# A message-passing layer: five gathered blocks from plain fetches of f16 halves of h, and outputs stored from ScalarE's queue five blocks behind

## What was changed

One block more is gathered, so 44 main blocks are left, and the gathered ones are attached to main blocks 12, 20, 26, 32 and 40. h goes to DRAM as the f16 pair `hl` (two times 96 values, as many bytes a row as before), and GpSimd's queue fetches it plainly into a buffer of its own, with no add. TensorE sums the fetched f16 rows with f16 one-hots into 192 columns of PSUM, and the edge rows with f32 one-hots onto the first 96 of them; DVE joins the halves. Edge rows and `dst` of gathered blocks now come through the same ring of three buffers as the others. The one-hots of a gathered block are f16 from DVE and widened on ScalarE. In an attached block its edge sum comes first and the gathered block's after it, and DVE writes the next block's edge one-hots after its last chunk. Outputs are stored from ScalarE's queue, five blocks behind, where SyncE's queue stored them seven behind. Small early tiles share memory that is used later; DVE makes the last three tiles of h; the residual is made in 6 pieces and not 9; key windows are fetched every 12 rows.

```diff
-GATHERED = 4
-ATTACHED = (14, 24, 34, 42)
+GATHERED = 5
+ATTACHED = (12, 20, 26, 32, 40)
-FETCH_EVERY = 25
-FETCH_PER = 3
-STORE_LAG = 7
+FETCH_ROWS = 12
+SOURCES_AT = (12, 20, 26)
+STORE_LAG = 5
+SCALAR_H = 46
-RES_ROWS = 5
+RES_ROWS = 8
...
-        h_dram = nc.dram_tensor("h_rows", [NT * P, C], F32).ap()
+        h_dram = nc.dram_tensor("h_rows", [NT * P, 2 * C], F16).ap()
...
+        RUNS = []
+        for b in range(NM):
+            RUNS.append(b)
+            if b in ATTACHED:
+                RUNS.append(NM + ATTACHED.index(b))
...
@@ GpSimd @@
-                        nc.gpsimd.indirect_dma_start(
-                            out=gathered[k][:, g, t, :], out_offset=None, in_=h_dram,
-                            in_offset=bass.IndirectOffsetOnAxis(ap=gather_src[k][:, g, t:t + 1], axis=0),
-                            compute_op=ALU.add).then_inc(gather_done[k], 16)
+                if r % (GROUPS * GT) == 0:
+                    pool.wait_ge(gather_src_in[j], 16 * GROUPS)
+                    if j == 1:
+                        pool.wait_ge(res_ready, len(RES))
+                    if j >= 2:
+                        pool.wait_ge(edges_done, runs_until(NM + j - 2))
+                nc.gpsimd.indirect_dma_start(
+                    out=gather_rows[k][:, g, t, :], out_offset=None, in_=h_dram,
+                    in_offset=bass.IndirectOffsetOnAxis(ap=gather_src[:, j, g, t:t + 1], axis=0)).then_inc(gather_done[k], 16)
+            fetched = WINS + 2
+            for r in range(GATHERED * GROUPS * GT):
+                if r and r % FETCH_ROWS == 0 and fetched < MPAIRS:
+                    fetch(fetched)
+                    fetched += 1
+                gather_row(r)
...
@@ VectorE @@
+            def rest_of_h():
+                v.wait_ge(norm_ready, 3)
+                for t in range(SCALAR_H, NT):
+                    last = nc.vector.tensor_scalar(h_sb[:, t, :], x_sb[:, t, :], rstd[:, t:t + 1], shift[:, t:t + 1], ALU.mult, ALU.add)
+                chain(last)
+                nc.vector.tensor_scalar(h_sb[:, SCALAR_H:NT, :], h_sb[:, SCALAR_H:NT, :], 0.0, None, ALU.max).then_inc(h_rest, 1)
...
             def gathered_hots(j):
-                relative(gather_dst[k], slice((NM + j) * GROUPS, (NM + j + 1) * GROUPS), 1, gather_rel, j + 2)
-                compare(1).then_inc(gather_hot, 1)
...
+                one_hots(gather_hot16[:, :, :], gather_rel16[:, :, :, :].rearrange("p g t two -> p (g t) two"), iota_z, GROUPS * GT, GROUP).then_inc(gather_narrow, 1)
+            def join_gathered(j):
+                v.wait_ge(edges_done, runs_until(NM + j))
...
+                nc.vector.tensor_reduce(gather_agg[:, :], agg_ps[ATTACHED[j] % 2][:, 2 * C:4 * C].rearrange("p (two c) -> p c two", two=2), AX_X, ALU.add).then_inc(gather_agg_read, 1)
...
-                if 2 <= b < NM - 1:
+                if 1 <= b < NM - 1 and attached(b) is None:
                     edge_hots(b + 1)
...
-                    if b + c == CHUNKS - 1:
+                    if (b == 0 or attached(b) is not None) and c == CHUNKS - 1:
                         edge_hots(b + 1)
...
@@ ScalarE @@
+            def gathered_hots(j):
+                act.wait_ge(gather_narrow, j + 1)
+                if j >= 1:
+                    act.wait_ge(edges_done, runs_until(NM + j - 1))
+                nc.scalar.activation(gather_hot[:, :, :], gather_hot16[:, :, :], ACT.Copy, scale=SCALE).then_inc(gather_wide, 1)
+            def store(b):
+                rows = min(P, N - b * P)
+                act.wait_ge(out_ready, b + 1)
+                nc.scalar.dma_start(out[b * P:b * P + rows, :], ob[b % OBS][0:rows, :]).then_inc(out_stored[b % OBS], 16)
...
+                if b >= STORE_LAG:
+                    store(b - STORE_LAG)
+                if attached(b - STORE_LAG) is not None:
+                    store_gathered(attached(b - STORE_LAG))
...
@@ TensorE @@
+            def sum_gathered_rows(rows, hots, sums):
+                for t in range(GT):
+                    for g in range(GROUPS):
+                        nc.tensor.matmul(sums[GROUP * g:GROUP * (g + 1), :], hots[:, g * GT + t, :], rows[:, g, t, :],
+                                         start=False, stop=False, skip_group_check=True)
...
-                            sum_edges(gathered[k], hot[1], agg_ps[b % 2][:, 2 * C:3 * C], True).then_inc(gather_summed, 1)
...
-                        sum_edges(edge_rows(b), hot[b % 2], agg_ps[b % 2][:, 0:C], here is None).then_inc(edges_done, 1)
+                        sum_edges(edge_rows(b), hot[b % 2], agg_ps[b % 2][:, 0:C], True).then_inc(edges_done, 1)
+                        if here is not None:
+                            k, s = gathered_buffer(here), run_of(NM + here)
+                            pe.wait_ge(gather_narrow, here + 1)
+                            pe.wait_ge(gather_done[k], (here // 2 + 1) * (16 * GROUPS * GT))
+                            sum_gathered_rows(gather_rows[k], gather_hot16, agg_ps[b % 2][:, 2 * C:4 * C])
+                            pe.wait_ge(gather_wide, here + 1)
+                            pe.wait_ge(edges_in[s % TURN], (s // TURN + 1) * (16 * GROUPS))
+                            sum_edges(edge_rows(NM + here), gather_hot, agg_ps[b % 2][:, 2 * C:3 * C], False).then_inc(edges_done, 1)
```

More of the change, by code:

```diff
@@ L54, in build @@
     ZW = NT * TILE_NODES
+    UNDER_H = NT - GROUPS * GT
     SAMPLES = -(-E // STEP)
@@ L60, in build @@
     GCOLS = PAIRS * 2 * GROUPS
+    assert 0 < UNDER_H < GROUPS * GT and RES_FIRST == GROUPS * GT
     SLOT_CUTS = [sum(SLOTS_AFTER[:o]) for o in range(OCTS + 1)]
@@ L100, in build, with early_words @@
         gathered = [gather_home[:, k, :, :, :] for k in range(2)]
-        gather_dst = [sb(f"gather_dst{k}", [P, GROUPS, GT], I32) for k in range(2)]
-        gather_src = [sb(f"gather_src{k}", [P, GROUPS, GT], I32) for k in range(2)]
+        gather_rows = [gathered[k].rearrange("p g t c -> p (g t c)").bitcast(F16).rearrange("p (g t c) -> p g t c", g=GROUPS, t=GT) for k in range(2)]
+        assert GATHERED * GROUPS * GT <= 5 * DK
+        sources_home = sb("sources", [P, 5 * DK], I32)
+        gather_src = sources_home[:, 0:GATHERED * GROUPS * GT].rearrange("p (j g t) -> p j g t", j=GATHERED, g=GROUPS)
+        gather_hot = sb("gather_hot", [P, GROUPS * GT, GROUP])
+        hot_words = gather_hot[:, :, :].rearrange("p t w -> p (t w)")
+        taken = [0]
+        def early_words(count):
+            taken[0] += count
+            assert taken[0] <= GROUPS * GT * GROUP
+            return hot_words[:, taken[0] - count:taken[0]]
+        gather_hot16 = sb("gather_hot16", [P, GROUPS * GT, GROUP], F16)
+        gather_rel16 = sb("gather_rel16", [P, GROUPS, GT, 2], F16)
         z_home = sb("z", [P, CHUNKS, CHUNK, ZW], F16)
@@ L109, in build @@
         rel16 = sb("rel16", [P, GROUPS, GT, 2], F16)
-        rel = [sb(f"rel{k}", [P, GROUPS, GT]) for k in range(2)]
+        rel = sb("rel", [P, GROUPS, GT])
         key2 = [sb(f"key{k}", [P, 2, 2 * TPB, 2], F16) for k in range(2)]
@@ L131, in build @@
         total = early[0:PAIRS, CONSTS_AT + 2 * P:CONSTS_AT + 3 * P]
-        stat = sb("stat", [P, 3, NT])
-        rstd = sb("rstd", [P, NT])
-        shift = sb("shift", [P, NT])
+        stat = early_words(3 * NT).rearrange("p (k t) -> p k t", k=3)
+        rstd = early_words(NT)
+        shift = early_words(NT)
         slo = lo_home[0:DP + 1, :, :, :].rearrange("p k t n -> p (k t n)")[:, 0:DK * P].rearrange("p (k n) -> p k n", n=P)
@@ L137, in build @@
         shi = z_home[0:DP + 1, :, :, :].rearrange("p k t n -> p (k t n)")[:, 0:DK * SH].rearrange("p (k n) -> p k n", n=SH)
-        s_v = sb("s_v", [DP + 1, 3, DK], I32)
-        s_key = sb("s_key", [DP + 1, 2, DK, 2], F16)
+        s_v = sources_home[0:DP + 1, 0:3 * DK].rearrange("p (a k) -> p a k", a=3)
+        s_key = sources_home[0:DP + 1, 3 * DK:5 * DK].bitcast(F16).rearrange("p (a k two) -> p a k two", a=2, two=2)
         falls = sb("falls", [DP + 1, 1])
-        hist = sb("hist", [P, PAIRS])
-        cnt = sb("cnt", [P, 2, PAIRS])
+        hist = early_words(PAIRS)
+        cnt = early_words(2 * PAIRS).rearrange("p (a q) -> p a q", a=2)
         keep = sb("keep", [P, 1])
@@ L161, in build @@
         place = sb("place", [P, GT])
-        iota_i = sb("iota_i", [P, P], I32)
+        iota_i = early_words(P).bitcast(I32)
         iota_w = sb("iota_w", [P, GROUP])
         iota_z = sb("iota_z", [P, P], F16)
-        z_marks_i = sb("z_marks_i", [P, ZW], I32)
+        z_marks_i = early_words(ZW).bitcast(I32)
         z_marks = sb("z_marks", [P, ZW], F16)
-        diff_i = sb("diff_i", [P, P], I32)
+        diff_i = early_words(P).bitcast(I32)
         ident = sb("ident", [P, P])
         ident16 = sb("ident16", [P, P], F16)
-        ones = sb("ones", [P, P])
-        base_i = sb("base_i", [P, PAIRS], I32)
+        ones = early_words(P)
+        base_i = early_words(PAIRS).bitcast(I32)
         base = sb("base", [P, PAIRS])
@@ L232, in build @@
```

(122 more changed lines are left out.)

55 lines of the change are left out of this document (24 added, 31 removed).

## The computation

```python
def _L0_gnn_ref(h, edge_attr, src, dst, W1, b1, W2, b2, eps):
    m = h[src] + edge_attr
    aggr = jax.ops.segment_sum(m, dst, num_segments=N_NODES)
    hidden = jax.nn.relu(aggr @ W1 + b1)
    mlp_out = hidden @ W2 + b2
    out = (1.0 + eps[0]) * h + mlp_out
    return out
h = jnp.maximum(_layernorm(x, axis=-1), 0.0)
x = x + _L0_gnn_ref(h, edge_attr_96, src, dst, W1, b1, W2, b2, eps)
```

## The kernel as it stood

| | |
|---|---|
| time, median of 3 runs | 559.49 us |
| the profiled execution: its time, its span | 553.94 us, 552.1 us |
| PE busy | 487.7 us (88%) |
| DVE busy | 485.9 us (88%) |
| ACT busy | 418.8 us (76%) |
| POOL busy | 336.4 us (61%) |
| granted TensorE clock, mean | 0.997 |
| DMA | 120.58 MB, mean 218 GB/s |

### Its profile

One profiled execution on the slowest core, in us unless ns is written; L12 is line 12 of the kernel. 1 busy time (PEld: TensorE's weight loads), 2 busy tenths in 40 slices (PEclk: granted clock), 3 DMA queues, 4 the chain that ended last, 5 costly groups with the idle time before them and its releaser, 6 DMA issues.

```text
span 552.1 us, 23317 instructions
## 1 busy us (share of the span) xinstructions
PE 487.7 (88%) x9560; PEld 457.6 (83%) x9560; DVE 485.9 (88%) x712; ACT 418.8 (76%) x637; POOL 336.4 (61%) x200
## 2 busy tenths in 40 slices
PE   0335899999999999999999899999998999999995
PEld 0224799889988988989999888999898989989994
DVE  7997999999998887889999878998998889889961
ACT  0899678778877768777887687888876878878771
POOL 1310003888888888888888888888888888200000
PEclk9999999999999999999999999999999999999998
DMA  7799988997898988998988789988977897766000
GB/s 188 248 294 273 266 273 236 283 249 173 238 251 209 256 246 218 274 301 229 219 238 209 168 232 285 293 225 218 253 185 186 229 235 202 203 200 215 6 10 20
DMA packets 99110, 120.58 MB, mean 218 GB/s; under 512 B 71160, under 2 KB 72792, under 8 KB 98870
## 3 DMA queue, kind: packets, MB, share of 16 engines
q1 hardware_dynamic: 74854, 108.13, 64.0%
q0 software_dynamic: 24144, 10.89, 15.4%
HBM read 112.50 MB, written 6.48 MB: 216 GB/s over the span
## 4 chain that ended last, share of the span: by engine, by line
PE 76%; ACT 8%; DVE 7%; issue 5%; DMA 3%; SPq 0%; DVEq 0%; ACTq 0%; POOLq 0%
PE agg_ps L1021 28%; PE oct_ps L1009 21%; PE agg_ps L1015 16%; PE key_ps L1033 5%; PE mlp_ps L1038 4%; ACT adj L858 3%; DVE lo_hot L561 3%; DVE z L561 2%; ACT gathered_edges L894 2%; DMA gathered_edges<-in_src 1%; DMA packed_keys<-adj 1%; PE key_ps L1026 1%; ACT hid L871 1%; ACT adj L875 1%; DMA win<-packed_keys,row_i 1%
## 5 line engine op out<-in xcount | busy, mean ns | idle before, releaser
L858 ACT ACTIVATE adj<-oct_ps 128x784 f16<-128x784 f32 x360 | 299.1, 866 | 98.9 <-PE oct_ps L1009 84.4
L490 POOL DMA_INDIRECT gathered_edges<-h_rows,gather_src x160 | 299.0, 1868 | 48.8 <-issue 48.8
L1021 PE MATMUL agg_ps<-hl,adj 128*128 128x192 f16 x2205 | 233.3, 246 | 2.2 <-issue 1.6
L561 DVE TENSOR_TENSOR lo_hot<-iota_z,key 128x2048 f16<-128x2048 f16 x180 | 219.0, 1217 | 0.0
L1009 PE MATMUL oct_ps<-z,lo_hot 128*128 128x98 f16 x2880 | 190.7, 208 | 18.4 <-DVE lo_hot L561 6.6
L1009 PEld LDWEIGHTS oct_ps<-z,lo_hot 128*128 128x128 f16 x2880 | 163.4, 99 | 24.4 <-issue 11.2
L561 DVE TENSOR_TENSOR z<-z_marks,key 128x1568 f16<-128x1568 f16 x180 | 174.0, 967 | 7.6 <-PE oct_ps L1009 6.7
L1021 PEld LDWEIGHTS agg_ps<-hl,adj 128*128 128x128 f16 x2205 | 173.5, 97 | 4.8 <-issue 2.5
L1015 PE MATMUL agg_ps<-edges,hot 128*32 128x96 f32 x3600 | 95.5, 250 | 12.9 <-issue 10.2
L1015 PEld LDWEIGHTS agg_ps<-edges,hot 128*32 128x32 f32 x3600 | 80.0, 111 | 24.4 <-issue 15.7
L461 POOL DMA_INDIRECT win<-packed_keys,row_i x23 | 31.9, 1388 | 73.1 <-DMA gathered_edges<-in_edge_attr 61.6
(11 more groups left out here) (126 smaller groups left out, 181.1 us busy)
## 6 DMA issues: line engine op xcount, KB each, us to landing
edges<-in_edge_attr SPq DMA_DIRECT2D x180, 480.0 KB
gathered_edges<-in_edge_attr SPq DMA_DIRECT2D x16, 480.0 KB
dst<-in_dst SPq DMA_DIRECT2D x180, 5.0 KB
gathered_edges<-h_rows,gather_src POOLq DMA_INDIRECT x160
out<-ob SPq DMA_DIRECT2D x45, 48.0 KB
packed_keys<-adj SPq DMA_DIRECT2D x1, 1632.0 KB, 7.2
h_rows<-gathered_edges SPq DMA_DIRECT2D x1, 1200.0 KB, 9.2
h_rows<-gathered_edges SPq DMA_DIRECT2D x1, 1152.0 KB, 8.8
```

Of the source, the lines that this page charges most:

```text
L490: nc.gpsimd.indirect_dma_start(out=gathered[k][:, g, t, :], out_offset=None, in_=h_dram, in_offset=bass.IndirectOffsetOnAxis(ap=gather_src ...
L561: return nc.vector.tensor_tensor(out.rearrange("p t (w two) -> p t w two", two=2), marks[0:out.shape[0], 0:width].rearrange("p (o w two) - ...
L858: return nc.scalar.activation(adj[k][:, :, 2 * OCT * o:2 * OCT * (o + 1)].rearrange("p h (t q) -> p t h q", q=2), oct_ps[:, o % 2, :].rear ...
L1021: last = nc.tensor.matmul(agg_ps[buf][:, 0:2 * C], adj[buf][:, h, :], hl[:, h, :], start=False, stop=(h == NT - 1), skip_group_check=True)
```

## Measured

Slower: a run takes 34.0% more time than it did.

The changed kernel takes 746.14 us (median of 10 runs, 740.55 to 751.99) against 559.01 us before (10 runs), or 187 us more; the ratio is 1.340, 95% interval 1.332 to 1.348. Ratios and intervals here are those of the fast runs alone, so they differ a little from the quotients of the medians. Its profiled execution has a span of 743.5 us and a mean granted clock of 0.857.

A forecast was written before the change was run, and what follows sets the result against it. From about 90 us on the chain ending last was taken to run through TensorE. Terms -10.9 - 16.0 + 23.0 gave -3.9 us, with smaller ones about -4 to -5.5; likeliest 554 us against 559.49, 8 times in 10 between 545 and 562.

The forecast's parts named there:

- A block gathered and not multiplied saves about 4 us.: Main blocks: one removed, -10.9 us; attachments four times 4.0 us before, five times 4.6 us after; sum -3.9 us.
- the attachments: Gathered blocks attached to main blocks: 4.0 us each, four times before; 4.6 us each, five times after.
- The f16 sum: In each attached block: 40 f16 products of 192 columns, estimated at 1.0 us.
- With no add the fetches load the DMA engines less, which gives 2 us back.: Row gathers without add may shorten the pauses inside the edge sum, 10.2 us in all: -2 us.
- The gathers should keep up.: GpSimd's row fetches come in time: a plain window fetch takes 1.17 us, a gather with add 1.72.
- the chance of 0.07 for slower: Whole kernel: chance 0.07 of being slower by over 2%.
- The strongest way to slower: plain fetches still take 1.72 us and windows come late, 570 us.: GpSimd: 12 gathers take 24 us per two blocks of 21.7; late windows stall the end 10 to 15 us.
- ScalarE's stores cost about 1 us.: ScalarE issues 49 stores, at 76% busy, with a part of it on the chain: +1 us.
- The three small terms: Lighter DMA load from gathers without add -2 us, ScalarE's stores +1 us, DVE's three tiles of h +1 us.

## Review

### Why the prediction was wrong

The main cause: GpSimd issued the 200 plain row fetches back to back, 0.95 us each and 1.25 us from start to start, where a fetch with the add had taken 1.72 and about 2.0 us; while it did, TensorE, ScalarE and VectorE hardly went on, partly waiting for each other and partly with all they needed at hand. Taking the add out of the kernel before, and nothing else, made it 703.1 us and not 562.1; with a pause of two small memsets after each such fetch it was 568.0 us. The changed kernel with such pauses took 584.8 us, without row fetches 550.1 us, and as it is 746.1 us.

- **"A block gathered and not multiplied saves about 4 us."** The forecast was -10.9 us for the block, +7 us for the attachments. Here the mechanism held as far as it can be seen. Without its fetches the changed kernel took 0.980 of the time before (550.1 against 563.3 us); part of those 13 us is what fetches cost before. The f16 sum was put at 1.0 us and took 0.94. An attachment was put at 3.8 us in its own block and 0.8 us behind it; the first one took 14.91 - 9.92 = 5.0 us in its own block in that run, as the sum of its edges paused once for 1.59 us.
- **"With no add the fetches load the DMA engines less, which gives 2 us back."** This step failed. I took the add for a cost of the fetch, and its absence for a relief. What the add did in this kernel was to hold GpSimd to one fetch in 1.84 us or more. The load did fall: in the kernel before, the fetches' queue moved 24,144 packets with the add and 6,224 without it. But the DMA engines weren't what held the kernel (in a burst their busy share was 0.16 to 0.22), and in place of -2 us the plain form alone, in the kernel before, brought +141 us. The forecast had no term for what the rate of the fetches does to the other engines.
- **"The gathers should keep up."** They did, and that was the trouble: a plain window fetch took 1.17 us at the median, so I knew that plain fetches would be faster, and asked only if they'd be in time, never what 160 or 200 of them in a row would do to the rest. The kernel before never has more than four plain fetches close together, so no row of it shows the effect; the chance of 0.07 for slower was too low for a pattern that its trace had no example of.
- **"The strongest way to slower: plain fetches still take 1.72 us and windows come late, 570 us."** Right that 12 rows to a window is tight, wrong in what it would do here: a plain fetch took 0.95 us at the median, so GpSimd was early, and waited 218.7 us for windows to be used. That wait cut the fetches into bursts. The rival was also priced too low. The 24 us are 12 fetches without the window fetch itself, which makes them 25.5. With the add put back in the changed kernel a fetch did take 1.72 us, the windows came late (DVE waited 72.0 us for them) and the kernel took 604.3 us, 42 over before and not 10 to 15; of that the six memsets that the run needs may be a part.
- **"ScalarE's stores cost about 1 us."** Moving them back to SyncE gave 756.3 us, so the loss isn't theirs. ScalarE's long pause from 113.2 us on also comes before the first store, at 142.7 us. The three small terms (-2, +1 and +1 us) sum to nothing, so the forecast of 554 us lay 1.6 us below its own sum of -3.9, without a term for it.
- **The clock.** The forecast has no term for it; its mean was 0.997 before and 0.857 after. From 90 to 100 us TensorE was busy for 7.0 of 10 us at a granted clock of 1.00, and from 100 to 110 us for 6.3 at 0.54. From 110 to 131 us, in a burst of fetches, it was busy for 5.0 of 21 us and was granted 0.50, its 1.2 GHz level, and this was still 0.50 from 131 to 137 us, when the products came back. TensorE was busy 556.8 us, against 480.5 us with the same products and no fetches. So a part of the loss, up to 76 us of busy time, is products at the lower clock or held in a stall. This follows from the fetches too.

How a faster GpSimd and a stalled rest feed each other is seen in one stretch of the changed kernel:

```profile
118.69 0.95 POOL L503 DMA_INDIRECT gathered_edges<-h_rows,sources  x1 [0.30 <-issue]
...
119.95 1.56 POOL L503 DMA_INDIRECT gathered_edges<-h_rows,sources  x1 [0.30 <-issue]
120.61 1.22 DVE L581 TENSOR_TENSOR lo_hot<-iota_z,key 128x2048 f16<-128x2048 f16 x1
...
121.81 1.72 POOL L503 DMA_INDIRECT gathered_edges<-h_rows,sources  x1 [0.31 <-issue]
122.63 1.22 DVE L581 TENSOR_TENSOR lo_hot<-iota_z,key 128x2048 f16<-128x2048 f16 x1
123.77 1.05 DVE L704 SCALAR_TENSOR_TENSOR x_sb<-gathered_edges,eps_sb,x_sb 128x768 f32<-128x768 f32 x1
123.84 0.94 POOL L503 DMA_INDIRECT gathered_edges<-h_rows,sources  x1 [0.30 <-issue]
```

While DVE writes one-hots a fetch takes 1.56 to 1.72 us here, and 0.94 to 0.95 when DVE is idle or, at 123.84 us, works on the residual in f32. In the whole trace the 92 row fetches with no DVE instruction beside them took 0.94 to 0.95 us, and the 48 beside both a `z` and a `lo_hot` 1.71 us at the median. So the more the others stall, the faster the fetches come. The Trainium skill, "DMA: Bandwidth & Descriptors", section "SWDGE vs HWDGE vs iDMA", says that GpSimd writes descriptors into memory that DVE locks it out of in its two-port mode; the trace agrees in that fetches take longer beside one-hots, and doesn't show the mode in which these ran. The way back, from the fetches to the stalls, rests on the runs alone.

What isn't settled is the resource that the fetches take from the others. It isn't the data: with plain fetches of 32 bytes a row and not 384 the kernel before still took 691.1 us. It isn't busy DMA engines. It grows with the rate at which fetches are issued: with plain fetches the kernel before took 703.1, 633.7 and 568.0 us at 1.25, 1.44 and 1.70 us between starts at the closest. (The spacing was made with memsets and a wait for them; at 1.84 us, made by the add, it took 562.1.) It also isn't gone with GpSimd's last fetch: that ended at 131.0 us, and TensorE's products were slow until 133.5. The writing of descriptors, the signals that tell the DMA queues of them, the counting of completions and a late supply of instructions to the other engines would all fit; no run tells them apart. On the last, the trace shows only that no block of instructions was moved between 101.5 and 134.5 us.

### What to carry to other kernels

When a change makes an instruction of GpSimd's DMA queue cheaper, look at what it follows and how many stand in a row; a cost per fetch can be the brake that the other engines live on. A stall that hits several engines at once, with no releaser in the profile and idle DMA engines, is looked for on the engine that is busy then. A row of indirect fetches that aren't urgent is better spread evenly over the blocks than left to a wait that releases them in bursts. How far apart is to be measured, as here, and too far costs too: pauses brought the changed kernel from 746.1 to 584.8 us, which is still 28 us above before, as rows then came late. Spreading by useful work and not by pauses wasn't run.

### What the runs showed of the hardware

- A plain indirect fetch of 128 rows is issued in 0.94 us at the least and one with the add in 1.53, each with 0.30 us before it. By the packet counts with and without the add in the kernel before, the plain one moves its rows in 16 packets of 3,072 bytes (8 rows) and the other in 128 of 384 bytes.
- Issued every 1.25 us, plain fetches of 384 bytes a row leave TensorE some 20 products in 10 us where it otherwise starts about 190, and fetches of 32 bytes a row leave it 27 and 9 in two stretches of 10 us. ScalarE and VectorE pause too: with its input ready ScalarE started once 10.8 us late and VectorE once 11.1 us.
- The Trainium skill, "Perfetto Trace Analysis", section "DMA Instruction — SWDGE (GPSIMD)", says that such an instruction's interval in a profile is the generation of descriptors and not the moving of data. The fetches of 32 bytes agree: in the kernel before they took the same 0.945 us at the median as plain ones of 384.
